# A selective scan with its products moved between VectorE, GpSimd, TensorE and the DMA queues

## The edit

The chunks are 512 columns, so there are 256 units in place of 128, and the loops are unrolled. B and C are first stored to HBM; SyncE then loads each row, spread over the 128 partitions, by one DMA each per chunk and state, four pairs ahead. `dtu` and `dA` lie in PSUM: GpSimd makes dt·u in SBUF and ScalarE copies it to PSUM, and ScalarE writes the exponential to PSUM. The product with C is on GpSimd, the copies of the last column on ScalarE. TensorE keeps the sums over the states.

```diff
-def scan(nc, name, ys, dt, u, bT, cT, A, sel, ident):
+def scan(nc, name, ys, dt, u, b_d, c_d, A, ident):
...
-        dbu = st.sb("dbu", [P, LC])
-        hc = [st.sb(f"hc{s}", [P, LC]) for s in range(2)]
+        hc = [st.sb(f"hc{s}", [P, CH]) for s in range(DEEP)]
+        step = [st.sb(f"step{d}", [P, CH]) for d in range(D)]
+        dbu = [st.sb(f"dbu{s}", [P, CH]) for s in range(2)]
...
-        b_ps = st.ps("b_ps", [P, LC])
-        c_ps = st.ps("c_ps", [P, LC])
-        y_ps = [st.ps(f"y_ps{d}", [P, LC]) for d in range(D)]
+        dtu = [[st.ps(f"dtu{s}{d}", [P, CH]) for d in range(D)] for s in range(2)]
+        dA = [st.ps(f"dA{s}", [P, CH]) for s in range(2)]
+        y_ps = [st.ps(f"y_ps{d}", [P, CH]) for d in range(D)]
...
+            @block.sync
+            def _(sp):
+                for j, (i, n) in enumerate(pairs):
+                    at = j % DEEP
+                    if j >= DEEP:
+                        sp.wait_ge(dbu_ready, D * (j - DEEP + 1))
+                    sp.dma_start(bb[at][:, :], b_d[n:n + 1, cols[i]].to_broadcast([P, CH])).then_inc(b_loaded[at], 16)
+                    if j >= DEEP:
+                        sp.wait_ge(hc_ready, D * (j - DEEP + 1))
+                    sp.dma_start(cb[at][:, :], c_d[n:n + 1, cols[i]].to_broadcast([P, CH])).then_inc(c_loaded[at], 16)
...
+            @block.gpsimd
+            def _(pool):
+                def steps(i):
+                    if i:
+                        pool.wait_ge(dtu_ready, i)
+                    for d in range(D):
+                        pool.tensor_tensor(step[d][:, :], dt[d][:, cols[i]], u[d][:, cols[i]],
+                                           ALU.mult).then_inc(step_ready, 1)
+                steps(0)
+                for m, (i, n, d) in enumerate(units):
+                    j = m // D
+                    pool.wait_ge(h_ready, m + 1)
+                    if m >= DEEP:
+                        pool.wait_ge(hc_used, m - DEEP + 1)
+                    if d == 0:
+                        pool.wait_ge(c_loaded[j % DEEP], 16 * (j // DEEP + 1))
+                    pool.tensor_tensor(hc[m % DEEP][:, :], h[m % DEEP][:, :], cb[j % DEEP][:, :],
+                                       ALU.mult).then_inc(hc_ready, 1)
+                    if n == S // 2 and d == 0 and i + 1 < NCH:
+                        steps(i + 1)
...
+            @block.scalar
...
+                    for d in range(D):
+                        last = act.activation(dtu[i % 2][d][:, :], step[d][:, :], ACT.Copy)
...
+                for m, (i, n, d) in enumerate(units):
+                    if m >= 2:
+                        v = (m - 2) % (S * D)
+                        act.wait_ge(h_ready, m - 1)
+                        act.activation(state[:, v:v + 1], h[(m - 2) % DEEP][:, CH - 1:CH], ACT.Copy).then_inc(saved, 1)
+                    act.activation(dA[m % 2][:, :], dt[d][:, cols[i]], ACT.Exp,
                                    scale=A[:, d * S + n:d * S + n + 1]).then_inc(dA_ready, 1)
...
             @block.vector
...
+                    dve.tensor_tensor(dbu[m % 2][:, :], dtu[i % 2][d][:, :], bb[j % DEEP][:, :],
+                                      ALU.mult).then_inc(dbu_ready, 1)
+                    dve.wait_ge(dA_ready, m + 1)
+                    dve.wait_ge(saved, max(1, m - 2))
+                    if m >= DEEP:
+                        dve.wait_ge(hc_ready, m - DEEP + 1)
+                    dve.wait_ge(dbu_ready, m + 1)
+                    dve.tensor_tensor_scan(h[m % DEEP][:, :], dA[m % 2][:, :], dbu[m % 2][:, :], state[:, v:v + 1],
+                                           ALU.mult, ALU.add).then_inc(h_ready, 1)
...
-            scan(nc, "g2s", dt, dt, u, bT, cT, w["A"], sel, ident)
+            b_d, c_d = (nc.dram_tensor(f"{n}_d", (16, N), F32, kind="Internal").ap() for n in "bc")
+            load(nc, "g2v", [(b_d, bT[:, :]), (c_d, cT[:, :])])
+            scan(nc, "g2s", dt, dt, u, b_d, c_d, w["A"], ident)
```

More of the change, by code:

```diff
@@ L1496, in _ @@
                 chain.step(dve.scalar_tensor_tensor(dt, dt, 0.0, e, ALU.max, ALU.add))
-def scan(nc, name, ys, dt, u, bT, cT, A, sel, ident):
+def scan(nc, name, ys, dt, u, b_d, c_d, A, ident):
     S = 16
     D = 2
-    LC = 1024
-    HC = LC // CH
+    DEEP = 4
+    units = [(i, n, d) for i in range(NCH) for n in range(S) for d in range(D)]
+    cols = [slice(i * CH, (i + 1) * CH) for i in range(NCH)]
     with Stage(nc, name) as st:
[L1507 to L1511, removed]
-        dbu = st.sb("dbu", [P, LC])
-        hc = [st.sb(f"hc{s}", [P, LC]) for s in range(2)]
-        state = st.sb("state", [P, S * D])
-        b_ps = st.ps("b_ps", [P, LC])
-        c_ps = st.ps("c_ps", [P, LC])
-        y_ps = [st.ps(f"y_ps{d}", [P, LC]) for d in range(D)]
-        bc_ready = st.sem("bc_ready")
-        bc_copied = st.sem("bc_copied")
-        bc_used = st.sem("bc_used")
+        bb = [st.sb(f"bb{s}", [P, CH]) for s in range(DEEP)]
+        cb = [st.sb(f"cb{s}", [P, CH]) for s in range(DEEP)]
+        h = [st.sb(f"h{s}", [P, CH]) for s in range(DEEP)]
+        hc = [st.sb(f"hc{s}", [P, CH]) for s in range(DEEP)]
+        step = [st.sb(f"step{d}", [P, CH]) for d in range(D)]
+        dbu = [st.sb(f"dbu{s}", [P, CH]) for s in range(2)]
+        state = st.sb("state", [P, S * D])
+        dtu = [[st.ps(f"dtu{s}{d}", [P, CH]) for d in range(D)] for s in range(2)]
+        dA = [st.ps(f"dA{s}", [P, CH]) for s in range(2)]
+        y_ps = [st.ps(f"y_ps{d}", [P, CH]) for d in range(D)]
+        b_loaded = [st.sem(f"b_loaded{s}") for s in range(DEEP)]
+        c_loaded = [st.sem(f"c_loaded{s}") for s in range(DEEP)]
+        step_ready = st.sem("step_ready")
         dA_ready = st.sem("dA_ready")
@@ L1529, in scan @@
         dtu_ready = st.sem("dtu_ready")
-        passed = st.sem("passed")
+        pairs = [(i, n) for i in range(NCH) for n in range(S)]
         with nc.Block() as block:
+            @block.sync
[8 more added lines that the diff above has]
+                    sp.dma_start(cb[at][:, :], c_d[n:n + 1, cols[i]].to_broadcast([P, CH])).then_inc(c_loaded[at], 16)
@@ L1542, in _ @@
             @block.tensor
             def _(pe):
[L1544 to L1573, removed]
+                for j, (i, n) in enumerate(pairs):
+                    if n == 0 and i:
+                        pe.wait_ge(y_taken, i)
+                    for d in range(D):
+                        m = j * D + d
+                        pe.wait_ge(hc_ready, m + 1)
+                        pe.matmul(y_ps[d][:, :], ident, hc[m % DEEP][:, :], start=n == 0,
+                                  stop=n == S - 1).then_inc(hc_used, 1)
+                    if n == S - 1:
+                        pe.drain().then_inc(y_ready, 1)
@@ L1575, in _, with store @@
             @block.scalar
             def _(act):
[L1577 to L1581, removed]
-                                   scale=A[:, d * S + n:d * S + n + 1]).then_inc(dA_ready, 1)
[L1584 to L1596, removed]
+                def store(i):
+                    act.wait_ge(y_ready, i + 1)
+                    for d in range(D):
+                        last = act.activation(ys[d][:, cols[i]], y_ps[d][:, :], ACT.Copy)
+                    last.then_inc(y_taken, 1)
@@ new lines, in steps @@
+                def steps(i):
+                    act.wait_ge(step_ready, (i + 1) * D)
+                    for d in range(D):
+                        last = act.activation(dtu[i % 2][d][:, :], step[d][:, :], ACT.Copy)
+                    last.then_inc(dtu_ready, 1)
+                steps(0)
+                for m, (i, n, d) in enumerate(units):
[4 more added lines that the diff above has]
+                    act.activation(dA[m % 2][:, :], dt[d][:, cols[i]], ACT.Exp,
+                                   scale=A[:, d * S + n:d * S + n + 1]).then_inc(dA_ready, 1)
+                    if n == 2 and d == 0 and i:
+                        store(i - 1)
+                    if n == S // 2 + 3 and d == 0 and i + 1 < NCH:
+                        steps(i + 1)
@@ L1598, in _ @@
+                store(NCH - 1)
             @block.vector
@@ L1600, in _ @@
                 dve.memset(state[:, :], 0.0).then_inc(saved, 1)
[L1601 to L1626, removed]
@@ new lines, in _ @@
+                for m, (i, n, d) in enumerate(units):
+                    v = n * D + d
+                    j = m // D
+                    if v == 0:
+                        dve.wait_ge(dtu_ready, i + 1)
+                    if d == 0:
+                        dve.wait_ge(b_loaded[j % DEEP], 16 * (j // DEEP + 1))
+                    if m >= 2:
+                        dve.wait_ge(h_ready, m - 1)
+                    dve.tensor_tensor(dbu[m % 2][:, :], dtu[i % 2][d][:, :], bb[j % DEEP][:, :],
[7 more added lines that the diff above has]
+                                           ALU.mult, ALU.add).then_inc(h_ready, 1)
```

## The program it belongs to

```python
dt = softplus(dbc[:, :8] @ w_dt + b_dt)          # (4096, 256)
B, C = dbc[:, 8:24], dbc[:, 24:]                 # (4096, 16) each
A = -exp(A_log)                                  # (256, 16)
dA = exp(dt[:, :, None] * A[None])
dBu = dt[:, :, None] * B[:, None, :] * u[:, :, None]
def step(h, inp):
    dAt, dBut, Ct = inp
    h = dAt * h + dBut                           # (256, 16)
    return (h, h @ Ct)
_, ys = lax.scan(step, zeros((256, 16)), (dA, dBu, C))
```

## Baseline

| what | us |
|---|---|
| device time, median of 3 runs (lowest, highest) | 9387.29 (9384.0, 9397.29) |
| the profiled execution: device time, span of its core | 9382.19, 9380.5 |
| scan stage: first and last instruction of `g2s` start at | 7133.20 and 7843.99 |
| VectorE busy in 7142 to 7842 | 629.00 of 700 |
| TensorE matmuls busy in 7142 to 7842 | 632.04 of 700 |
| ScalarE busy in 7142 to 7842 | 263.09 of 700 |
| VectorE's copies of the last column, 128 of them | 19.7 |
| ScalarE's copies of B and C, 64 each | 65.6 and 65.1 |
| TensorE's sums over the states, 512 matmuls | 368.1 |
| DMA in the page's first three slices, GB/s | 275, 308, 286 |

### One profiled run, no edit

How to read it: one execution, slowest core, us unless ns; L and a number is a source line. 1 busy time by engine, 2 the same in 40 slices (tenths; PEclk the granted TensorE clock), 3 DMA queues, 4 the chain that set the end, 5 groups by cost and what they waited for, 6 DMA issues and landing times. The chain is left out here.

```text
span 9380.5 us, 72696 instructions
## 1 busy us (share of the span) xinstructions
PE 6431.7 (69%) x20922; PEld 3108.5 (33%) x20922; DVE 5015.9 (53%) x11960; ACT 2032.9 (22%) x2355; POOL 93.4 (1%) x150
## 2 busy tenths in 40 slices
PE   4696666665555555401777797997945896989888
PEld 2243443443333333301342223332411333534342
DVE  3404777775887778697228711444048896230022
ACT  2202332332222222200000154222022333000023
POOL 0000000000000000000000000000000000000000
PEclk9896666666666666655776798999966777889989
DMA  8870000000000000000420000000700000017600
GB/s 275 308 286 1 1 1 1 1 1 1 1 1 1 1 1 1 1 0 11 179 110 18 1 1 20 0 0 11 278 0 0 0 0 10 0 70 273 238 0 9
DMA packets 98657, 495.06 MB, mean 53 GB/s; under 512 B 6953, under 2 KB 8763, under 8 KB 76604
## 3 DMA queue, kind: packets, MB, share of 16 engines
q1 hardware_dynamic: 95972, 485.37, 13.9%
q10 hardware_dynamic: 2280, 5.74, 0.2%
HBM read 488.99 MB, written 2.10 MB: 52 GB/s over the span
## 5 line engine op out<-in xcount | busy, mean ns | idle before, releaser
L604 PE MATMUL b0a_lg<-b0q_kT,b0a_q 64*128 64x512 f32 x1024 | 915.3, 1073 | 522.4 <-ACT b0a_logit L656 517.2
L604 PEld LDWEIGHTS b0a_lg<-b0q_kT,b0a_q 64*128 64x128 f32 x1024 | 319.2, 326 | 1029.0 <-ACT b0a_logit L656 612.2
L631 PE MATMUL b0a_acc<-b_xa,b0a_probT 128*128 128x128 f32 x4096 | 610.0, 300 | 0.0
L697 DVE MAX8 b0a_cand<-b0a_logit 128x8 f32<-128x64 f32 (+1 forms) x3072 | 582.2, 237 | 34.6 <-ACT b0a_logit L656 27.2
L443 DVE SCALAR_TENSOR_TENSOR b0a_cscr<-b0a_cexp,b0a_small 128x512 f32<-128x512 f32 (+1 forms) x832 | 515.1, 619 | 153.5 <-ACT b0a_logit L656 137.5
L631 PEld LDWEIGHTS b0a_acc<-b_xa,b0a_probT 128*128 128x128 f32 x4096 | 563.6, 214 | 15.3 <-ACT b0a_probT L670 15.3
L612 PE MATMUL b0a_acc<-b0a_ones,b0a_count 128*1 128x1 f32 x128 | 12.1, 164 | 716.7 <-DVEq L756 716.7
L656 ACT ACTIVATE b0a_logit<-b0a_lg 128x1024 f32<-128x1024 f32 x256 | 255.6, 1023 | 936.2 <-DVEq L785 573.8
L619 PE MATMUL b0a_tr<-net_ident,b0a_prob 128*128 128x128 f32 x2048 | 375.1, 323 | 75.3 <-DVEq L784 54.4
L670 ACT ACTIVATE b0a_probT<-b0a_tr 128x512 f32<-128x512 f32 x512 | 305.8, 597 | 488.2 <-PE b0a_tr L619 488.2
L1552 PE MATMUL g2s_y_ps<-g2s_hc,net_ident 128*128 128x512 f32 x512 | 368.1, 872 | 57.7 <-DVE g2s_hc L1623 57.7
(11 more groups left out here) (608 smaller groups left out, 10166.1 us busy)
## 6 DMA issues: line engine op xcount, KB each, us to landing
rs_a<-in_adj_n SPq DMA_DIRECT2D x32, 2048.0 KB, 19.8
rs_b<-in_adj_t SPq DMA_DIRECT2D x32, 2048.0 KB, 22.8
b0g_slot<-in_adj_t SPq DMA_DIRECT2D x32, 2048.0 KB, 7.8
g1a_slot<-in_adj_t SPq DMA_DIRECT2D x32, 2048.0 KB, 7.9
g2g_slot<-in_adj_t SPq DMA_DIRECT2D x32, 2048.0 KB, 7.8
g3a_slot<-in_adj_n SPq DMA_DIRECT2D x32, 2048.0 KB, 7.9
g3c_slot<-in_adj_t SPq DMA_DIRECT2D x32, 2048.0 KB, 7.9
net_x<-in_x SPq DMA_DIRECT2D x2, 2048.0 KB
```

Source lines behind the costliest of these rows:

```text
L604: last = pe.matmul(lg[:, c // 2 % 2, c % 2 * CH:(c % 2 + 1) * CH], q[s][:, :], kT[:, c * CH:(c + 1) * CH], start=True, stop=True)
L631: last = pe.matmul(acc[s], probT[:, n * P:(n + 1) * P], xa[:, n, :], start=n == 0, stop=n == NT - 1)
L697: yield dve.max(cand[s][:, c, :], logit[s][:, c * chunk:(c + 1) * chunk])
```

## On the chip

Change in run time: -2.2%.

The changed kernel takes 9177.88 us (median of 4 runs, 9173.31 to 9179.93) against 9385.65 us before: ratio 0.9777, with a 95% interval of 0.976 to 0.9794. It is 208 us faster. The prediction was 9212 us, 9170 to 9300.

The account below looks back on a forecast made before the run. VectorE was taken to bound the scan stage, 713 us; 256 x 1.97 = 505 us, plus 18 of gaps, about 5 each for store, start and end, gave some 538 us, 175 less: kernel 9212 us, range 9170 to 9300.

Parts of the forecast that it names:

- GpSimd and VectorE exclude each other: In the scan: they serialise when VectorE reads two SBUF operands, about 2 us lost to each; one PSUM operand removes most.
- the unit at 1.97 us of work and 0.07 of gaps: VectorE per scan unit: scan 1285 ns plus product with B sized at 688 ns, 256 units 505 us, gaps 18 us.
- The store of B and C to HBM: Added to the scan stage for storing B and C before the DMA spread: about 5 us.
- The start: Added at the start of the scan stage: 5 us.
- the end: Added at the end of the scan stage: 5 us.
- GpSimd's product, put at 1.16 us: GpSimd's product with C per unit: half of 2.32 us, below VectorE's 2.04, so GpSimd keeps up.
- One reading: In the scan of the kernel before: VectorE bounds it and every other engine is less busy.
- The rival: In the scan: serialisation stays despite PSUM, unit 3.2 us, stage about 835 us, kernel 9510 us; slower had chance 0.10.
- about 2 us lost: Kernel before: VectorE's product took 3.37 instead of 1.22 us, its scan 4.31 instead of 2.35, against a GpSimd pair.
- The forecast for the run with the decays alone in SBUF: Scan waits some 0.65 us for GpSimd, a unit lasts 2.65 us, the kernel takes 9340 us (9310 to 9370).
- The parts that were thought to help: In the scan: VectorE loses the 19.7 us of last-column copies and the idle time from ScalarE's copies of B and C.
- the DMA spread is no limit: Loads of B and C: 512 KB per 4 us, 130 GB/s, against 275 to 308 earlier; below 80 GB/s would hurt.

## Looking back

### Why the prediction was right

**The main cause is that VectorE no longer multiplies by C.** VectorE sets the pace of the scan: before, it was busy in 629 of 700 us there, and it waits for almost nothing after. With the product put back on VectorE and all the rest of the change kept, the kernel took 9383.71 us, against 9177.88 us with the product on GpSimd and 9385.65 us before. The scan lasts 720.6 us that way and 528.8 with the product on GpSimd, so the move is worth 192 us in the scan, and the rest of the change costs 6.

**It pays in full only because one operand of each VectorE instruction lies in PSUM.** The forecast was that GpSimd and VectorE exclude each other when VectorE reads two operands from SBUF, and that one operand in PSUM lifts it. That is what the runs show. In the changed kernel the two run side by side, 1.28 us for a scan and 1.27 for GpSimd's product, 2.00 us per unit. With dt·u and the decays (the operand of the scan) both back in SBUF, the scan shows 2.08 us, the unit lasts 2.79, and the kernel takes 9392.8 us: as long as the one before. With both operands in SBUF the move gained nothing, and without the move their place in PSUM gained nothing. One of the two in PSUM is enough for most of the gain: with dt·u alone back in SBUF the kernel took 9191.8 us, with the decays alone 9235.48, still 150 us less than before. The decays matter more, since VectorE's product with B is nearly always ahead of GpSimd's, and GpSimd has the time to wait.

The Trainium skill, "SBUF — State Buffer", section "Who interferes with whom", says that a VectorE instruction with two SBUF inputs contends with a GpSimd instruction that reads SBUF for ports that the two share, and that one with at most one SBUF input, outside the modes that use two ports, does not. The traces agree: beside GpSimd the scan took 2.08 us with both inputs in SBUF and 1.28 with one in PSUM. The Trainium skill, "SBUF — State Buffer", section "SBUF: two separate sides", says that whichever of the two starts first has the shared pair for the whole instruction. By the recorded times it is less: with the decays alone in SBUF a product of GpSimd was recorded at 7160.84 us for 1.27 us, and the scan that waited for it got going at 7161.48 + 1.71 - 1.28 = 7161.91, 1.07 us after that start and 0.20 before the recorded end. Whether the pair is free by then or the record overstates the instruction, no run shows.

**The sum, term by term.** The prediction put the unit at 1.97 us of work and 0.07 of gaps; it lasts 2.00. The product with one operand in PSUM took 665 ns, not the 688 of the addition that it was sized by, and starts 0.08 us before the recorded end of the scan; a gap of 0.13 us stands between product and scan, where the later operation needs the earlier one's result: 0.67 + 0.13 + 1.28 - 0.08 = 2.00. Over 256 units that is 10 us less than forecast. The store of B and C to HBM, put at 5 us, cost 7: from the scaling of A to the first instruction of the scan it is 8.3 us instead of 0.9. The start took 3.7 us and the end 4.5, put at 5 each. Together the scan saved 185.6 us where 175 were forecast. GpSimd's product, put at 1.16 us, took 1.27; that cost nothing, since GpSimd waited 173.3 us for the scans. Of the 34 us by which the kernel came out under the forecast of 9212, some 11 are the scan's; nearly all the rest lies in stages that the prediction held to be unchanged, and that part is luck.

**One reading was wrong.** The prediction held every other engine to be less busy than VectorE, but from 7142 to 7842 us TensorE's matmuls were busy 632.04 us and VectorE 629.00. It did no harm here: the change also takes the spread of B and C, 154.1 + 137.3 = 291.4 us of matmuls, off TensorE. No run left the spread there. With the 368.1 us of the sums over the states that would be 659.5 us at the durations of the kernel before, more than the 529 that the scan now lasts, so the DMA spread may well be a condition of the gain; this is an estimate and was not tried.

**The rival was overpriced.** The prediction's worst case added GpSimd's whole product, 1.16 us, to each unit and ended at 9510 us. With both operands in SBUF the unit grew by 0.79 us and the kernel ended at 9392.8. The step of it that failed is reading "about 2 us lost" to a 2.32 us product as full serialisation. In the kernel before, the pair of GpSimd products that ran against VectorE took 6.53 us itself instead of 4.64 (start us, duration us, instruction):

```profile
7479.88 6.53 POOL L1539 TENSOR_TENSOR g2s_dtu<-g2b_dt,g_u 128x1024 f32 x2 [173.30 <-DVE g2s_h L1618]
```

VectorE's product and scan lost 2.15 and 1.96 us to it, not 2.32 each. With both operands in SBUF 0.48 of the 1.27 us were not lost: GpSimd's product and the scan each start before the recorded end of what they wait for, by 0.14 and 0.20 us, and 0.13 fall into a gap that is there in any case. So the part that is not lost weighs more in the shorter instructions: 0.17 and 0.36 of 2.32 us before, 0.48 of 1.27 here. The forecast for the run with the decays alone in SBUF had the same fault: it expected 0.65 us per unit and 9340 us, and the run showed 0.43 at first, 0.15 once GpSimd had fallen behind, and 9235.48 us.

**The parts that were thought to help and, on balance, don't.** VectorE lost 74 us of idle time and 19.7 us of copies, but the short units cost it as much. With the product on VectorE and the rest of the change kept, its busy time rose from 645.0 to 681.7 us, though the copies were gone, because instructions of 512 columns cost more than half of one of 1024 (scan 1283 ns against half of 2351, product with B 684 against half of 1224); the store took 7 us more, and 47.5 us of gaps stand before the three operations. Longer units were not tried. The kernel before allots 4096 columns of PSUM to the scan (B, C and two sums, 1024 each) and the changed kernel as many (four of dt·u, two of decays, two sums, 512 each); with dt·u left in SBUF, at the price of 14 us, two decays and two sums of 1024 would take the same 4096. That the DMA spread is no limit is read from the trace: loads landed in 3.6 and 3.3 us, four pairs ahead, and nothing waited for one.

**What stays open.** By the medians the kernel gained 208 us and the scan gives 186 of them. The other 22 us lie in stages with unchanged code, whose time differs between executions: outside the stretch between the two marks the profiled run took 8666.1 us before and 8649.4 after, and 8635.8 to 8655.2 in the four runs with one thing undone. One place is TensorE's work in the projection after the second aggregation: its eight steps came 7.49 us apart in the profiled run before, at a mean granted clock of 0.51, and 4.22 after, at 1.00 (the lower and the upper of TensorE's two levels, 1.2 and 2.4 GHz). In the run with both operands in SBUF it was at 0.51 again, in the one with the product on VectorE at 1.00, while an earlier part of the kernel was 19 us later after the change than before. Whether the change has any part in it was not tried.

### What to carry to other kernels

Before work is moved from VectorE to GpSimd, look at where VectorE's operands lie: with two in SBUF in every instruction the move gained nothing, with one of each in PSUM the engines ran side by side and it gained 2.2%. If there is room for one operand alone, put that of the VectorE instruction into PSUM which would otherwise wait for GpSimd: here the scan's place was worth 58 us and the product's 14. And price an exclusion by the part of the winner's run that is left when the loser is ready, as a trace shows it, and look at who is first in the steady state.

### What was not expected of the hardware

The exclusion between VectorE and GpSimd ends before the recorded instruction does: with both operands in SBUF and with the decays alone there, the scan got going 0.20 us before the recorded end of GpSimd's 1.27 us product. The small state operand, one SBUF column per unit, doesn't count as a second one: the scan with the decays in PSUM, dbu and the state in SBUF took at most 1285 ns beside GpSimd.

An engine that falls behind can make the exclusion cheaper: with the decays alone in SBUF, GpSimd a unit or two late brought the unit from 2.43 to 2.15 us.

TensorE's mean granted clock in 7140 to 7640 us was 0.83 of full speed in the changed kernel, and 0.54, near the lower of its two levels (1.2 and 2.4 GHz), both with the product on VectorE and with both operands in SBUF. No idle time of VectorE or GpSimd in these two scans has an instruction of TensorE at its end, so there it cost nothing that the traces show.
